# One-hot fields of a second block of samples made during the first, and changed spacing of comparisons, in a recommender tower

## The diff under test

In block 0, TensorE makes one-hot fields 0 to 3 of block 1 (before: fields 0 and 1) and does it between the gram tiles of the first half and the transposes of the second; the first two are set aside in h2 and copied to fieldsT once the gram tiles of block 0 are done. In block 1 the transposes of groups 0 to 4 alternate with one-hot fields 4 to 8. The parts of the first layer's weights that were staged in h2 move to h1, and two of the four are loaded later. VectorE makes the comparisons of four units of block 1 in block 0. For blocks after the first, the copy of the dense field is followed by a drain, the third unit has a drain in the middle of each half, and the last unit, of one field, is laid out with gaps as the first two are. The set of matmuls in all is the same. Blocks 2 to 7 keep their order.

```diff
--- before.py
+++ after.py
@@ -32,7 +32,7 @@
 
 def apart(n, j):
 
-    return n > 0 and j < APART_UNITS
+    return n > 0 and (j < APART_UNITS or UNIT * (j + 1) > ONEHOTS[n])
 
 
 def unit_row(fields):
@@ -95,7 +95,9 @@
     UNITS_BEFORE = [sum(UNITS[:n]) for n in range(NB + 1)]
     LAST_OF_UNIT = [(n, min(UNIT * (u + 1), ONEHOTS[n]) - 1) for n in range(NB) for u in range(UNITS[n])]
     EARLY, EARLY_AT, LAYER3_AT = 2, NG - 2, NH + 1
-    EARLY_ONEHOTS = [0] + [2] * (NB - 1)
+
+    ASIDE = 2
+    EARLY_ONEHOTS = [0, 2 + ASIDE] + [2] * (NB - 2)
 
 
     FIRST_TURNS = {min(2 * g + 1, NO - 1): g for g in range(TG[0])}
@@ -194,6 +196,7 @@
         pairs_moved_pool = [sem(f"pairs_moved_pool{h}") for h in range(TB)]
         pairs_hi_made = sem("pairs_hi_made")
         pairs_lo_made = sem("pairs_lo_made")
+        aside_in_fields = sem("aside_in_fields")
         h2_weighted = sem("h2_weighted")
         h2_summed = sem("h2_summed")
         y_stored = sem("y_stored")
@@ -208,8 +211,8 @@
         assert TB * NG_MAX * D >= NI * P
 
         h1_flat = h1[:, :, :].rearrange("p c b -> p (c b)")
-        w1_places = [h1_flat[:, 0:U1], h1_flat[:, U1:2 * U1],
-                     h2[:, :, :].rearrange("p c b -> p (c b)"), h1_flat[:, 0:U1]]
+        w1_places = [h1_flat[:, 0:U1], h1_flat[:, U1:2 * U1]] * 2
+        assert ASIDE == C2
 
         def unit(f):
 
@@ -305,7 +308,6 @@
             eng.dma_start(w3_sb[:, :], w3).then_inc(weights_loaded, 16)
             eng.dma_start(b1_sb[:, :], b1).then_inc(weights_loaded, 16)
             eng.dma_start(b2_sb[:, :], b2).then_inc(weights_loaded, 16)
-            load_unit(NO + 2)
 
             def store_y(n):
                 eng.wait_ge(bank_out, NUMBER["layer3", n, 0] + 1)
@@ -322,8 +324,9 @@
                     load_unit(NO + 1)
                 move_pairs(eng, n, 0, MOVES, pairs_moved[0])
                 if n == 0:
-                    eng.wait_ge(lo_made, NO + 1)
-                    load_unit(NO + 3)
+                    for f in (NO + 2, NO + 3):
+                        eng.wait_ge(lo_made, f - 1)
+                        load_unit(f)
                 eng.wait_ge(dense_split, n + 1)
                 load_dense(n + 1)
                 move_pairs(eng, n, 1, MOVES, pairs_moved[1])
@@ -412,6 +415,8 @@
                 if h == 0:
                     eng.wait_ge(bank_out, NUMBER["onehot", n, ONEHOTS[n] - 1] + 1)
                     eng.wait_ge(dense_in_fields, n + 1)
+                    if n == 1:
+                        eng.wait_ge(aside_in_fields, ASIDE)
 
             def layer1_products(n, c, tiles, first, last):
                 ps = last_ps[c] if last_block(n) else bank(("layer1", n, c))[:, 0:BS]
@@ -473,6 +478,10 @@
                         onehots(0, f)
                         if f in FIRST_TURNS:
                             transposes(0, 0, FIRST_TURNS[f])
+                elif n == 1:
+                    for g in range(TG[1]):
+                        onehots(1, EARLY_ONEHOTS[1] + g)
+                        transposes(1, 0, g)
                 else:
                     for k in range(max(TG[n] - EARLY, ONEHOTS[n])):
                         if EARLY_ONEHOTS[n] <= k < ONEHOTS[n]:
@@ -486,11 +495,24 @@
                     layer1(n - 1)
                 transposes(n, 1, 0)
                 tile_in_fields(n, 0)
-                for m in range(max(NH, TG[n] - 1)):
-                    if m < NH:
-                        grams(n, [m])
-                    if m < TG[n] - 1:
-                        transposes(n, 1, 1 + m)
+                if n == 0:
+                    grams(0, [0])
+                    transposes(0, 1, 1)
+                    grams(0, [1])
+                    onehots(1, 0)
+                    grams(0, [2])
+                    onehots(1, 1)
+                    grams(0, [3])
+                    for f in (2, 3):
+                        transposes(0, 1, f)
+                        onehots(1, f)
+                    transposes(0, 1, 4)
+                else:
+                    for m in range(max(NH, TG[n] - 1)):
+                        if m < NH:
+                            grams(n, [m])
+                        if m < TG[n] - 1:
+                            transposes(n, 1, 1 + m)
                 if 0 < n < NB - 1:
                     layer2(n - 1)
                 tile_in_fields(n, 1)
@@ -498,7 +520,7 @@
                 if 0 < n < NB - 1:
                     layer3(n - 1)
                 grams(n, range(LAYER3_AT, EARLY_AT))
-                if n < NB - 1:
+                if 0 < n < NB - 1:
                     for g in range(EARLY):
                         transposes(n + 1, 0, g)
                     for f in range(EARLY_ONEHOTS[n + 1]):
@@ -527,11 +549,23 @@
             def onehots_out(n, f):
                 k = NUMBER["onehot", n, f]
                 eng.wait_ge(bank_made, k + 1)
-                if f == 0 and n > 0:
+                if f == (ASIDE if n == 1 else 0) and n > 0:
                     eng.wait_ge(gram_made, NG * n)
                 eng.activation(fieldsT[:, :, :, NI - f].rearrange("p (h g) q -> p h q g", g=GR),
                                layer_ps[k % 2][:, 0:BS].rearrange("p (h q g) -> p h q g", q=QUADS, g=GR),
                                ACT.Copy).then_inc(bank_out, 1)
+
+            def set_aside(f):
+                k = NUMBER["onehot", 1, f]
+                eng.wait_ge(bank_made, k + 1)
+                eng.activation(h2[:, f, :], layer_ps[k % 2][:, 0:BS], ACT.Copy).then_inc(bank_out, 1)
+
+            def aside_out(f):
+                eng.wait_ge(bank_out, NUMBER["onehot", 1, f] + 1)
+                eng.wait_ge(gram_made, NG)
+                eng.activation(fieldsT[:, :, :, NI - f].rearrange("p (h g) q -> p h q g", g=GR),
+                               h2[:, f, :].rearrange("p (h q g) -> p h q g", q=QUADS, g=GR), ACT.Copy)\
+                   .then_inc(aside_in_fields, 1)
 
             def pairs_high(n, h=None):
                 if last_block(n):
@@ -600,6 +634,17 @@
                         onehots_out(0, f)
                         if f in FIRST_TURNS:
                             fields_out(0, 0, FIRST_TURNS[f])
+                elif n == 1:
+                    onehots_out(1, ASIDE + 1)
+                    for f in range(ASIDE):
+                        aside_out(f)
+                    for g in range(TG[1]):
+                        onehots_out(1, EARLY_ONEHOTS[1] + g)
+                        fields_out(1, 0, g)
+                        if g == 1:
+                            for f in (NO + 2, NO + 3):
+                                split_high(f)
+                    pairs_high(0)
                 else:
                     for k in range(max(TG[n] - EARLY, ONEHOTS[n])):
                         if 0 < k < ONEHOTS[n]:
@@ -614,25 +659,35 @@
                     for c in range(C1):
                         layer1_out(n - 1, c)
                 fields_out(n, 1, 0)
-                for m in range(max(NH, TG[n] - 1)):
-                    if m < NH:
-                        gram_out(n, m)
-                    if m < TG[n] - 1:
-                        fields_out(n, 1, 1 + m)
                 if n == 0:
-                    for f in range(NO, NU):
+                    gram_out(0, 0)
+                    fields_out(0, 1, 1)
+                    gram_out(0, 1)
+                    set_aside(0)
+                    gram_out(0, 2)
+                    set_aside(1)
+                    gram_out(0, 3)
+                    for g in range(2, TG[0]):
+                        fields_out(0, 1, g)
+                    for f in (NO, NO + 1):
                         split_high(f)
+                else:
+                    for m in range(max(NH, TG[n] - 1)):
+                        if m < NH:
+                            gram_out(n, m)
+                        if m < TG[n] - 1:
+                            fields_out(n, 1, 1 + m)
                 if 0 < n < NB - 1:
                     layer2_out(n - 1)
                     layer3_out(n - 1)
                 for m in range(NH, EARLY_AT):
                     gram_out(n, m)
-                if n < NB - 1:
+                if 0 < n < NB - 1:
                     for g in range(EARLY):
                         fields_out(n + 1, 0, g)
                 for m in range(EARLY_AT, NG):
                     if m == NG - 1 and n < NB - 1:
-                        onehots_out(n + 1, 0)
+                        onehots_out(n + 1, 0 if n else ASIDE)
                     gram_out(n, m)
             move_pairs(eng, NB - 1, 1, LAST_ACT[1], pairs_moved_act)
             pairs_high(NB - 1, 0)
@@ -667,6 +722,8 @@
                     mm.then_inc(onehot_ready, 1)
                 else:
                     for c in range(half * HC, (half + 1) * HC):
+                        if n > 0 and j == APART_UNITS and c % HC == HC // 2:
+                            eng.drain()
                         eng.tensor_scalar(onehot[:, u % RING, c, 0:size], ids_all[:, j * PAIR:j * PAIR + size],
```

(48 more changed lines are left out.)

## The program it belongs to

```python
e = jnp.stack([tbl_f[ids[:, f]] for f in range(26)], axis=1)   # 2048 x 26 x 128, float32
T = jnp.concatenate([r_dense[:, None, :], e], axis=1)          # 27 fields per sample
Z = jnp.einsum('bnd,bmd->bnm', T, T)
z = Z[:, iu0, iu1]                                             # the 351 pairs n < m
h = jnp.concatenate([z, r_dense], axis=1)                      # 2048 x 479
h = jnp.maximum(h @ W_top1 + b_top1, 0.0)                      # 512
h = jnp.maximum(h @ W_top2 + b_top2, 0.0)                      # 256
y = h @ W_top3                                                 # 2048 x 1
```

## The kernel as it stood

| what | value |
|---|---|
| time, median of 3 runs | 398.52 us (397.36 to 399.92) |
| time of the profiled execution | 399.12 us |
| its span | 397.3 us |
| PE (TensorE matmul) busy | 367.8 us, 93% |
| DVE (VectorE) busy | 234.7 us, 59% |
| ACT (ScalarE) busy | 178.3 us, 45% |
| POOL (GpSimd) busy | 283.7 us, 71% |
| rows gathered on POOL, L356, 272 instructions | 277.1 us, 1019 ns each; 84.1 us idle before them, of that 81.7 issue |
| chain that ended last | PE 67%, POOL 15%, issue 7%, ACT 5%, DMA 4% |

### One profiled run, no edit

How to read it: one execution, slowest core, us unless ns; L and a number is a source line. 1 busy time by engine, 2 the same in 40 slices (tenths; PEclk the granted TensorE clock), 3 DMA queues, 4 the chain that set the end, 5 groups by cost and what they waited for, 6 DMA issues and landing times.

```text
span 397.3 us, 7852 instructions
## 1 busy us (share of the span) xinstructions
PE 367.8 (93%) x2976; PEld 353.8 (89%) x2976; DVE 234.7 (59%) x502; ACT 178.3 (45%) x388; POOL 283.7 (71%) x287
## 2 busy tenths in 40 slices
PE   0867897899999999999999999999999999999976
PEld 0867687899999999999999999999999999999965
DVE  4999932786348671878348671868348671832420
ACT  3551434544364363644364363544364363644432
POOL 6787777877777777877777777877777777873320
PEclk9998969999999999999999999999999999999989
DMA  7876223252224423252224323252224323221110
GB/s 264 317 256 226 60 60 103 65 183 54 72 69 115 139 59 83 56 193 55 72 60 123 133 58 83 57 192 54 72 61 125 131 59 82 56 58 35 22 20 1
DMA packets 22530, 39.55 MB, mean 100 GB/s; under 512 B 6954, under 2 KB 14415, under 8 KB 22494
## 3 DMA queue, kind: packets, MB, share of 16 engines
q0 software_dynamic: 9184, 18.00, 17.2%
q1 hardware_dynamic: 13170, 21.00, 16.1%
q10 hardware_dynamic: 140, 0.07, 0.1%
HBM read 35.94 MB, written 0.01 MB: 90 GB/s over the span
## 4 chain that ended last, share of the span: by engine, by line
PE 67%; POOL 15%; issue 7%; ACT 5%; DMA 4%; SPq 1%; DVE 0%; ACTq 0%; POOLq 0%
PE layer L391 26%; PE gram_ps L405 21%; POOL rows L356 15%; PE layer L456 5%; PE turned L378 4%; PE layer L422 3%; PE layer L424 3%; PE layer L423 3%; DMA h<-in_tables 2%; ACT fieldsT L532 2%; ACT gram L562 1%; DMA pairs<-rows 1%; ACT fieldsT L525 1%; PE layer L464 1%; DMA rows<-in_table,gather_ids 1%
## 5 line engine op out<-in xcount | busy, mean ns | idle before, releaser
L356 POOL DMA_INDIRECT rows<-in_table,gather_ids x272 | 277.1, 1019 | 84.1 <-issue 81.7
L391 PE MATMUL layer<-onehot,table_hi 128*128 128x256 f32 x576 | 142.1, 288 | 17.3 <-DVE table_lo L728 9.8
L391 PE MATMUL layer<-onehot,table_lo 128*128 128x256 f32 x576 | 139.8, 284 | 0.0
L391 PEld LDWEIGHTS layer<-onehot,table_hi 128*128 128x128 f32 x576 | 110.4, 192 | 20.2 <-issue 17.8
L405 PE MATMUL gram_ps<-fieldsT 128*122 128x104 f32 x1024 | 120.7, 273 | 1.3 <-issue 1.2
L405 PEld LDWEIGHTS gram_ps<-fieldsT 128*122 128x122 f32 x1024 | 116.7, 191 | 5.3 <-issue 4.4
L391 PEld LDWEIGHTS layer<-onehot,table_lo 128*128 128x128 f32 x576 | 110.5, 192 | 0.0
L562 ACT ACTIVATE gram<-gram_ps 26x208 f32<-26x208 f32 x180 | 60.7, 337 | 62.2 <-PE gram_ps L405 37.9
L670 DVE TENSOR_SCALAR onehot<-ids_all,row_number 128x512 fp32r<-128x512 int32 (+1 forms) x208 | 79.9, 445 | 9.7 <-issue 5.7
L664 DVE TENSOR_SCALAR onehot<-ids_all,row_number 128x513 fp32r<-128x513 int32 x112 | 74.9, 734 | 10.4 <-DMA ids_all<-in_ids_t 10.4
L532 ACT ACTIVATE fieldsT<-layer 128x256 f32<-128x256 f32 x72 | 45.4, 636 | 65.9 <-PE layer L391 58.4
(11 more groups left out here) (67 smaller groups left out, 204.9 us busy)
## 6 DMA issues: line engine op xcount, KB each, us to landing
ids_all<-in_ids_t SPq DMA_DIRECT2D x8, 778.5 KB
rows<-in_table,gather_ids POOLq DMA_INDIRECT x272, 2.7
ids_all<-in_ids_t SPq DMA_DIRECT2D x8, 519.0 KB
gram<-in_tables SPq DMA_DIRECT2D x7, 512.0 KB, 5.5
h<-in_tables SPq DMA_DIRECT2D x2, 512.0 KB, 7.4
denseT<-in_dense SPq DMA_DIRECT2D x8, 128.0 KB
h<-in_w SPq DMA_DIRECT2D x4, 256.0 KB, 3.5
pairs<-gram SPq DMA_DIRECT2D x15, 39.0 KB
```

Source lines behind the costliest of these rows:

```text
L356: eng.indirect_dma_start(rows[:, h, f, :], None, gather_tables[f], bass.IndirectOffsetOnAxis(ap=gather_ids[:, n * TB + h, f:f + 1], axis=0))\
L391: mm = eng.matmul(bank(use)[:, 0:BS], part[:, f, half * HC + c, :], onehot[:, u % RING, half * HC + c, f % UNIT * BS:(f % UNIT + 1) * BS], ...
```

## Timing with the edit

New time over old: 1.0086, so slower.

The changed kernel took 402.6 us (median of 10 runs, 401.02 to 402.95) against 398.69 us for the kernel before on the same chip; the ratio on record is 1.0086, 95% interval 1.0065 to 1.0106 (the quotient of the two medians is 1.0098). It is slower by some 3.9 us. The profiled execution took 402.82 us with a span of 401.0 us.

What follows compares the result with a forecast made beforehand. No single engine was taken to bound the kernel: TensorE mostly, but GpSimd's gathered rows at the opening of block 2. The sum was 398.5 - 1.6 (gathers) + 0.3 (lower clock) = 397.2 us, range 394.9 to 400.5.

Steps and rivals of the forecast that it cites:

- TensorE gets 6 to 9 us ahead of block 2: Blocks 0 and 1: one-hot matmuls needing no rows fill TensorE's holes, so about 6 to 9 us leave its order.
- gathered rows bind the opening of block 2: Opening of block 2: an early TensorE waits for rows of the gather at 114.30 us, landing about 116.85; gain is GpSimd's.
- what the gathers win: Gathers between 35 and 115 us: of about 3.3 us excess, drains and gaps win back some 1.3 to 2 us.
- a lower clock ahead of block 2: Ahead of block 2: TensorE's new wait may bring a lower clock, put at 0.3 us of cost.
- The strongest way to a slower end: TensorE waits before block 2, then half clock for some 6 us: about 3.3 us lost against 1.3 won, 400.5 us.

Runs made afterwards that it cites:

- the spacing alone: Kernel before plus only the change's drains (behind the dense copy, in the third unit) and gapped last unit, in the old order of work: 398.83 us, ratio 1.0006.

## Looking back

### Why the prediction was wrong

**The main cause.** The kernel became 3.9 us slower (402.6 against 398.69 us) because VectorE's program makes four half-units of comparisons (four each) for block 1, 7.9 us of work (59.25 to 67.14 us), ahead of its copy of gram tile 4 of block 0. That copy frees the PSUM buffer that gram tile 6 needs. TensorE waited 6.55 us for it, and tiles 6 and 7 then ran at half clock, 6.79 us for the two against 3.63 for the two before them. With those comparisons put behind the copies of tiles 4 and 5, and nothing else changed, the wait was 1.93 us and the kernel took 397.63 us. With half of them ahead, the wait was 2.68 us and the kernel took 398.32 us.

**Step that failed: TensorE gets 6 to 9 us ahead of block 2.** The prediction counted 6 to 9 us of idle time and low clock in block 0 and at the start of block 1 as won, because matmuls that need no rows stand in it. The waits for rows did go, from 5.2 us to none. But it did not follow the other engines' new orders to the next thing that TensorE needs, a free PSUM buffer, and so put that wait at nothing. In its place came the 6.55 us for VectorE's copy, then 2.48 us ahead of the layer of block 0, where ScalarE now splits the pairs behind its last one-hot copy of block 1. TensorE finished the opening of block 2 (its transposes of the rows gathered for that block) at 122.47 us instead of 118.97: 3.5 us late, not early. That gap is still there at the gram tiles of the last half (372.74 against 369.17 us), since TensorE is busy 43.93 of 44 us in a later block, before and after, and can't catch up.

The Trainium skill, "TensorE: Matmul & The Clock Gate", section "Architectural detail: the array is 16× 32×32, not 1× 128×128", states that the queues of ScalarE and VectorE are strict FIFO. The trace agrees: the copy of tile 4 starts at 67.32, 0.19 us after the last comparison, though ScalarE could begin its part of the same tile at 62.19.

**Step that held: gathered rows bind the opening of block 2.** It could not show in the changed kernel, where TensorE came after the rows. With the long wait taken away or cut short, TensorE waited at the opening for the rows of the 84th gather, and the opening followed it: that gather started at 112.72, 112.88, 113.69 and 115.30 us in four kernels, and the opening was done at 117.32, 117.54, 118.33 and 119.96 us.

**Term that had its size, but not for the reason given: what the gathers win.** The prediction said that drains and gaps win back 1.3 to 2 us of the time by which some gathers exceed the usual one. In the changed kernel the 84th gather came 1.27 us earlier, and with the comparisons behind the copies 1.58 us. But the stretch from the 24th gather to the 84th, 78.30 us before and 76.91 after, was 77.05 us with the new order alone, without these drains and gaps, and 77.23 with drains and gaps alone, in the old order. Either one wins most of the 1.39 us, and the two don't add up. In the new order no comparison follows the copy of the dense field in block 1, so the gather there took 0.96 us without a drain, against 2.29 before.

**The forecast time.** With the comparisons put behind the copies the kernel took 397.63 us, near the 397.2 us that was forecast for a TensorE that does not stall. That is 1.0 us less than the kernel before, but not clear of noise (ratio 0.9985, 0.9965 to 1.0004). A further one-hot field of block 1 moved between gram tiles 5 and 6 gave the same 397.63 us, beside a kernel before at 398.49 (ratio 0.9965, 0.9936 to 0.9995). The 0.3 us that the prediction put on a lower clock ahead of block 2 was not seen: from 100 to 125 us the clock stood at 1.00 in the changed kernel and in the one with the comparisons behind the copies.

**What drains and gaps gained alone.** Drains and gaps in the old order took 398.83 us (ratio 1.0006, 0.9978 to 1.0034). Before the change TensorE and the rows reached the opening of block 2 within 0.1 us of each other, so rows that come 1.05 us earlier find TensorE not ready. The prediction read this meeting as a bound by GpSimd alone. What the new order gains without drains and gaps, once those comparisons stand behind the copies, was not run.

**The strongest way to a slower end** was named as a lower clock after a wait ahead of block 2, 400.5 us. A lower clock was part of the loss, but 50 us earlier and after another wait. (Its sum takes 3.3 us for some 6 us at half clock, which lose 3.0.) The new order without drains and gaps took 402.47 us, so these have no part in the loss.

**What stays open.** How the loss divides between the wait and the clock that falls with it was not separated: in every run with a shorter wait tiles 6 and 7 also took less time (5.28 to 5.68 us against 6.79). The clock's share is no fixed price either: after the same 2.48 us wait ahead of the layer of block 0 the clock stayed at 1.00 in the changed kernel (76 to 100 us) and fell to 0.93 in the one with the comparisons behind the copies, where the wait for rows hid it. How far TensorE could run ahead if tile 6 came earlier is open too: putting a one-hot field between tiles 5 and 6 moved tiles 4 and 5 by 1.87 us, but not tile 6 (61.84 against 61.68 us), which waits for nine DMAs of pairs.

### What to carry to other kernels

When work is moved ahead on one engine to feed another, look at what it now stands in front of: here 7.9 us of comparisons that nobody needed yet delayed a copy of 0.36 us that freed a PSUM buffer, and cost more than the holes it was to fill. Put copies that free a buffer ahead of work made in advance, and trace each buffer of the engine that shall gain to its next reader before its idle time is counted as won. Where two engines arrive at a point together, a part of a change that makes one of them quicker gains little alone: here rows that came 1.05 us earlier did not show in the time.

### What the runs showed of the hardware

A gather's instruction on GpSimd that begins beside a copy of VectorE that an ungapped group of four comparisons follows (128x512, int32 to fp32r) ends 0.12 to 0.13 us after the group and takes 2.05 to 2.33 us instead of 0.95. There are six such gathers in the kernel before, six in the new order without drains and gaps, and one in the kernel that has two of the four half-units behind the copy of gram tile 7, where no drain stands between. Where a drain stands behind the copy none is left: from 95 us on no gather of the changed kernel takes over 1.38 us. One place in a later block, first without and then with the drains:

```profile
209.16 2.30 POOL L359 DMA_INDIRECT rows<-in_table,gather_ids  x1 [0.30 <-issue]
209.70 1.64 DVE L725 TENSOR_SCALAR onehot<-ids_all,row_number 128x512 fp32r<-128x512 int32 x4
```

```profile
209.04 0.94 POOL L359 DMA_INDIRECT rows<-in_table,gather_ids  x1 [0.30 <-issue]
209.97 1.95 DVE L727 TENSOR_SCALAR onehot<-ids_all,row_number 128x512 fp32r<-128x512 int32 x4 [0.17 <-issue]
```

Gathers that ran wholly beside the gapped form (128x513) kept 0.94 to 0.96 us, 40 of them in the kernel before, though one such comparison takes 735 ns against 475 in the mean of the 128x512 ones (140 to 184 us of that kernel). Gathers that ran wholly beside an ungapped group took at most 1.19 us there, so the group alone doesn't make the long ones. Three more gathers, of 1.67 to 1.92 us in three kernels, lay beside a VectorE operation with two inputs and no ungapped group; why they are long is open.

The Trainium skill, "SBUF — State Buffer", section "Who interferes with whom", says that a VectorE instruction in a 2-port mode holds the port pair shared with GpSimd for its whole length. The ends above agree with that for the last comparison of a group; no trace shows an instruction's mode, or why GpSimd isn't let in between the comparisons.

The same last block ran at two speeds: from its last gram tiles to the end of the span it took 28.13 to 28.26 us in six of the eight profiles, and 26.69 and 26.70 in two. The two windows that follow show the granted clock (third from the end) in the last layers, first of the kernel before, then of the kernel with the spacing alone, whose code there is the same:

```profile
384.00:388.00 4.00, 3.87 (x22) 3.88 (x23) 0.07 (x1) 0.95 (x2) 0.00 (x0) 0.65 0.00 0
```

```profile
383.00:387.00 4.00, 3.47 (x29) 3.48 (x30) 0.47 (x2) 0.96 (x3) 0.00 (x0) 1.00 0.00 0
```

A fall to the lower level came or did not come after the same wait of about 2 us for the last pairs. That is 1.5 us in the time, as much as the gains that were looked for here, so starts inside the trace told these kernels apart better than single times, as far as the 24th gather started alike.
